# Six, and at a layer's end six or ten more, constant matmuls on TensorE in a four-layer sparse graph network

**Profile.** The page is one execution under the profiler, slowest core; times in us unless marked ns, Lnnn a source line. Parts: engine busy times, 40 slices in busy tenths (PEclk is TensorE's granted clock), DMA queues, the critical chain, the costliest instruction groups (busy, mean ns, idle before and its releaser), DMA issues.

```text
span 2264.3 us, 40197 instructions
## 1 busy us (share of the span) xinstructions
PE 1608.9 (71%) x12173; PEld 1339.2 (59%) x12236; DVE 1606.5 (71%) x7023; ACT 1152.7 (51%) x2215; POOL 1367.0 (60%) x1420
## 2 busy tenths in 40 slices
PE   4757777776786547888886856654887875777765
PEld 3424454454454547777775756554877765777765
DVE  2768899998999755888865554544687876577775
ACT  4776777777775016556642212112555543555553
POOL 3033433433443677777755777777777777777773
PEclk9878887887877555666655555555565555555555
DMA  9999999999996121222211222222222222222211
GB/s 359 412 418 352 412 415 411 409 406 406 412 407 236 26 36 29 34 37 36 36 25 31 36 36 34 36 36 35 31 36 37 36 34 37 32 35 36 36 33 23
DMA packets 95060, 337.54 MB, mean 149 GB/s; under 512 B 27597, under 2 KB 39885, under 8 KB 61870
## 3 DMA queue, kind: packets, MB, share of 16 engines
q1 hardware_dynamic: 50688, 281.86, 30.7%
q0 software_dynamic: 43840, 48.49, 13.7%
q10 hardware_dynamic: 302, 4.55, 0.7%
HBM read 321.38 MB, written 13.40 MB: 148 GB/s over the span
## 4 chain that ended last, share of the span: by engine, by line
POOL 35%; DMA 16%; issue 16%; PE 14%; DVE 14%; ACT 5%; DVEq 0%; POOLq 0%; ACTq 0%; SPq 0%
POOL adjq L585 19%; POOL arena L585 15%; DMA adjq<-adj 14%; PE ps L816 8%; ACT arena L1035 2%; ACT arena L1064 2%; PE ps L661 2%; PE ps L757 1%; PE ps L675 1%; DVE arena L1419 1%; DVE arena L1573 1%; ACT arena L1047 1%; DMA adjq<-table,arena 1%; PE ps L796 1%; DMA table<-tab 1%
## 5 line engine op out<-in xcount | busy, mean ns | idle before, releaser
L585 POOL DMA_INDIRECT arena<-table,arena x682 | 680.0, 997 | 615.8 <-DVE arena L1451 291.0
L585 POOL DMA_INDIRECT adjq<-table,arena x688 | 669.3, 973 | 247.5 <-issue 207.2
L1035 ACT ACTIVATE arena<-adjq 128x2048 bf16<-128x2048 int32 x256 | 488.8, 1909 | 182.9 <-DMA adjq<-adj 168.1
L816 PE MATMUL ps<-adjq,arena 128*128 128x66 f32 x1968 | 427.2, 419 | 138.5 <-ACT arena L1064 81.8
L816 PEld LDWEIGHTS ps<-adjq,arena 128*128 128x128 f32 x1968 | 418.8, 329 | 146.3 <-ACT arena L1064 87.1
L816 PE MATMUL ps<-arena 128*128 128x66 f32 x1836 | 338.3, 372 | 89.6 <-ACT arena L1064 46.0
L816 PEld LDWEIGHTS ps<-arena 128*128 128x128 f32 x1836 | 331.4, 284 | 96.4 <-ACT arena L1064 49.6
L1560 DVE TENSOR_SCALAR arena<-arena 128x128 bf16<-128x128 bf16 x1536 | 374.5, 279 | 3.8 <-issue 3.7
L1064 ACT ACTIVATE arena<-arena 128x128 f32<-128x128 bf16 x1152 | 341.6, 387 | 4.5
L757 PE MATMUL ps<-arena 128*128 128x512 bf16 (+2 forms) x1729 | 304.6, 346 | 14.0 <-issue 13.4
L1047 ACT ACTIVATE arena<-ps 128x1024 bf16<-128x1024 bf16 (+1 forms) x150 | 140.5, 988 | 287.6 <-PE ps L881 285.1
(11 more groups left out here) (194 smaller groups left out, 2076.2 us busy)
## 6 DMA issues: line engine op xcount, KB each, us to landing
adjq<-adj SPq DMA_DIRECT2D x256, 1024.0 KB, 8.6
table<-tab SPq DMA_DIRECT2D x80, 138.0 KB, 3.0
adjq<-table,arena POOLq DMA_INDIRECT x688
arena<-table,arena POOLq DMA_INDIRECT x682
arena<-x_turned ACTq DMA_DIRECT2D x1, 2048.0 KB, 17.6
nodes<-x ACTq DMA_DIRECT2D x1, 2048.0 KB, 24.4
result<-nodes SPq DMA_DIRECT2D x16, 128.0 KB, 2.0
w<-weights ACTq DMA_DIRECT2D x1, 346.8 KB
```

The costliest lines, as they stand in the source:

```text
L585: pool.indirect_dma_start(feat_of(l, g, g % 4)[:, e, :], None, rows, bass.IndirectOffsetOnAxis(ap=idx[:, at:at + 1], axis=0)).then_inc(gat ...
L816: mm = pe.matmul(ps[:, 6, k * TC:(k + 1) * TC], row(j), edges(e), start=first, stop=last)
L1035: act.activation(ab[:, b, r * QC:(r + 1) * QC], adjq[:, r, :], ACT.Copy, accum_out=rs[:, bass.ds(t, 1), r]).then_inc(converted, 1)
```

**Timings so far.**

| what | value |
|---|---|
| median of 3 runs | 2266.63 us (2264.47 to 2272.19) |
| profiled execution, its span | 2266.06 us, 2264.3 us |
| GpSimd share of the chain that ended last | 35% |
| 850 to 1000 us (in layer 1): busy GpSimd, TensorE; granted clock | 114.35 us, 126.92 us; 0.63 |
| 1300 to 1450 us (in layer 2): the same | 113.74 us, 95.81 us; 0.50 |
| 2050 to 2264 us (in layer 4): the same | 138.13 us, 146.10 us; 0.55 |
| the last piece of 46 sum matmuls on the chain, from 2243.91 us | 10.09 us |
| the last gather on the chain (DMA), from 2230.45 us | 3.52 us |

**Reference program.**

```
def gat(h):                              # block 0 (twice), 2 and 3
    Wh = h @ W
    e = leaky_relu(Wh @ a1 [:, None] + Wh @ a2 [None, :])
    att = softmax(where(adj > 0, e, -big), axis=1)
    return att @ Wh                      # elu in blocks 0 and 3
def mean(x):                             # block 1
    x1 = (adj == 1) @ x / degree
    return concat([x1, x], 1) @ weight + bias
x = layernorm(x + block(x, adj))         # for the four blocks in turn
```

**Change tried.** In layers 1, 3 and 4 each group gets six matmuls of a constant 128x128 matrix with a constant 128x512 bf16 matrix into PSUM bank 0, ahead of its sums. Where the last groups of layers 1, 2 and 3 drain, six more stand at the head of the turn NGR + 1 (the second after the last group's sums), and in layer 1 ten more at the head of the turn after it. Nobody reads what they write.

```diff
+                def constant_matmuls(n):
+                    for _ in range(n):
+                        pe.matmul(ps[:, banks[0], :], identb, sid[:, 0:4, :].rearrange("p b c -> p (b c)"), start=True, stop=True)
+
                 def turn_of(g, i, f):
                     b = f % 2
                     last_products = l == 1 and isinstance(g, int) and g >= NGR - 1
+                    if isinstance(g, int) and g == NGR + 1:
+                        constant_matmuls(6)
+                    if last_products and g == NGR + 2:
+                        constant_matmuls(10)
                     if last_products and g == NGR + 1:
                         turn(2, g - 2, b, Sparse)
                         product(2, g - 2, b, Sparse)
...
                     if follows:
                         product(AFTER[l][0], g - 2, b, Sparse)
+                    if gat and has(g):
+                        for _ in range(6):
+                            pe.matmul(ps[:, banks[0], :], identb, sid[:, 0:4, :].rearrange("p b c -> p (b c)"), start=True, stop=True)
                     if has(g):
                         if not gat:
                             pe.wait_ge(gathered[b], all_gathered(l, i))
```

**Forecast.** It took GpSimd to bound the kernel behind layer 0, with only drains able to pay: 7 us from turns and products, 5 from last sums, perhaps 1 in layer 4, 13 at best, cut to 9; 2257.5 us, between 2247 and 2267.

**Outcome.** About level: a run takes 0.38% less time than it did.

The kernel after takes 2261.69 us (median of 14 runs), the kernel before 2269.11 us beside it (14 runs): the ratio is 0.9962, with a 95% interval of 0.9954 to 0.9970, so 7.4 us by the medians. The profiled execution after has a span of 2258.9 us (2264.3 us before), and the mean granted clock of TensorE is 0.673 (0.645 before).

The account below looks back on a forecast made before the run.

Parts of the forecast that it names:

- GpSimd sets the pace behind layer 0; a faster TensorE gains nothing in mid-layer.: Behind layer 0: a group's gathers take about 21 us, TensorE about 18 us; gain in mid-layer nothing, only drains can pay.
- the six waits that it counted: GpSimd's waits for data between 700 and 2264 us, placed at the borders of layers, 69.3 us in all.
- Turns and products in the drains give back 7 us.: Drains of layers 1 to 3: a high clock gives back about 1.8 us per turn and product, 7 us in all.
- this loss: Layer 1's drain: the ten matmuls ahead of the last turn, in 1.30 us of idle time, may take 2 us back.
- two pairs: Layer 1's drain: two pairs of a turn and a product, each giving back about 1.8 us.
- The share of layer 2's end: Drain of layer 2: one pair of a turn and a product, giving back about 1.8 us of the 7 us.
- The last group's sums give 1.8 us in each of layers 1, 3 and 4.: Last groups of layers 1, 3 and 4: sums of 10.09 us shorten by 1.8 us each, limited by ScalarE; 5 us.
- Six constants fit into a group's slack.: Groups in mid-layer: six constant matmuls, about 2.1 us, fit the slack, much of it where TensorE waits for ScalarE's rows.

**Why the prediction was right about the time and wrong about the place.**

The time was forecast at 2257.5 us, about 9 us faster; measured were 7.4 us, 2261.69 against 2269.11 us (ratio 0.9962, 0.9954 to 0.9970). The account behind it was wrong in its first step: the gain came from the body of layer 1, which the sum put at nothing. That the number came near is luck.

**The main cause.** The end of layer 1 came when TensorE was done, not when GpSimd was. TensorE starts the layer late: its slot values of the first group, the first work that it does on the gathered rows, began 26 us after the group's last gather was issued. Its groups were a little shorter than the gathers of one (20.7 us apart from the 4th to the 15th, against 21.8 us), but 16 groups were too few to catch up. In a group of mid-layer TensorE waited some 2.4 us for ScalarE's scaled rows and then did its 46 sums in about 10 us, at the low clock. The six constant matmuls mostly fill 1.46 us of that wait, the first 22 of the sums then take about 130 ns each in place of 211 ns, and TensorE catches up with the gathers before the layer ends. This is the last gather of the 15th group and the start of the same group's slot values, first before, then after (timelines of GpSimd and TensorE):

```profile
1127.06 1.02 POOL L585 DMA_INDIRECT adjq<-table,arena  x1 [0.30 <-issue]
1138.21 1.13 PE L796 MATMUL ps<-arena 128*128 128x48 bf16 x23
```

```profile
1127.55 0.94 POOL L585 DMA_INDIRECT adjq<-table,arena  x1 [0.30 <-issue]
1132.24 1.10 PE L796 MATMUL ps<-arena 128*128 128x48 bf16 x23 [3.28 <-DVE arena L1604]
```

The lag is 11.2 us before and 4.7 us after, and after it is TensorE that waits. The time from the layer's first work on TensorE to its last sums fell from 342.07 to 335.50 us. With the six matmuls in layer 1 alone, and none elsewhere, the kernel took 2259.19 us against 2269.81 us before (ratio 0.9953, 0.9938 to 0.9968), so this accounts for the whole gain. With all the constants cut to 8 columns, which take 0.30 us in place of 1.46 us, it took 2270.11 us (1.0005, 0.9996 to 1.0014): the gain hangs on the clock. The granted clock in the body of layer 1 is 0.64 before, 0.73 after, 0.70 with the six in this layer alone and 0.64 with 8 columns.

The Trainium skill, page "TensorE: Matmul & The Clock Gate", section "What's actually happening", says that "the default state is throttled, and activity releases the throttle". This case's trace agrees in the first sums of a group: they take 211 ns each after an idle wait, and about 130 ns, at a granted clock of 1.00, after a wait that constants had filled in part. In the last 24 sums of the group the clock fell to 0.50, with TensorE at work.

**"GpSimd sets the pace behind layer 0; a faster TensorE gains nothing in mid-layer."** This step failed for layer 1. It was drawn from GpSimd having no wait inside a layer, and from TensorE needing about 18 us of a group's 21 us. (Of the six waits that it counted at the layers' borders, two, 30.3 us, stand inside layer 0, whose last gather is at 793 us.) TensorE's groups were indeed the shorter ones; what was left out is the lag with which it starts the layer. With four buffers for its gathers GpSimd can run ahead of TensorE, and the debt then appears as a wait at the layer's border: 17.97 us at the first gather of layer 2, a row that was read as part of the drain. The chain of the layer's body would have told it: the sums on TensorE have 42.0% of it, and no gather has a large share. The mean busy share (127 of 150 us) hid that most of the rest of TensorE's time was waiting for ScalarE in its own chain. For layers 2, 3 and 4 the step holds. In layer 3 TensorE starts 22 us behind, but in the kernel before it has caught up by the 13th group (4.1 us). This is the chain of the kernel before in the body of layer 3 (1590 to 1880 us):

```profile
by line: POOL adjq L585 41.5%; POOL arena L585 34.0%; issue 23.3%; DMA adjq<-table,arena 1.2%; DVE arena L1593 0.3%; POOLq L601 0.2%; POOLq L614 0.0%; DVEq L1590 0.0%; POOLq L619 0.0%
```

Gathers and the pauses between them are 98.8% of it, and over 99% of the chains in the bodies of layers 2 and 4. In the kernel with the six but no drain constants, the six raised the clock in layer 3 from 0.59 to 0.69 and shortened next to nothing: the stretch from GpSimd's 29th gather of layer 2 (the first that needs the last three groups of the table) to its 29th of layer 4 took 701.75 us before and 701.51 us then. In the whole change it was 699.41 us, and the wait ahead of that gather of layer 4 fell from 4.63 to 0.75 us. The time does not show this: the gathers of layer 4 alone differ by as much between single executions (312.7 to 315.3 us from the 29th to the last in the six kernels).

The page "Perfetto Trace Analysis" of the Trainium skill says, under "Optimization Strategy", that the most-contended engine can change between regimes of a kernel. The two chains, of layer 1 and of layer 3, agree.

**"Turns and products in the drains give back 7 us."** Not shown, and in layer 1 the opposite. One turn and one product there did fall from 1.47 and 2.10 us to 0.92 and 1.16 us. But the ten constants ahead of them took 4.47 us, where 1.30 us was idle before, so that the stretch from the last sums to the last product grew from 25.56 to 27.51 us; with the drain constants left out and the six kept it is 25.81 us. The prediction had put this loss at 2 us and the gain at 3.6 us, two pairs. In layer 3 the stretch shrank by 0.8 us (1900.03 to 1911.72 us before, 1893.74 to 1904.61 us after). The share of layer 2's end could not count: no gather of layer 3 waited for the table, neither before nor after. With the drain constants alone the kernel took 2267.66 us against 2269.81 us (0.9988, 0.9979 to 0.9997), and its drain of layer 1 was no shorter (26.33 us, 25.56 us before), nor that of layer 3 (11.69 us in both); what makes these 2 us stays open.

**"The last group's sums give 1.8 us in each of layers 1, 3 and 4."** The size was not the same in all three. In layer 1 the sums of the last group went from 10.08 to 8.89 us. ScalarE held the last 36 of them up for only 0.42 us, and they took 7.14 us, 198 ns each, at a granted clock of 0.59. In layer 3 the last group went from 19.07 us, counted from its first matmul to its last sum, to 16.65 us. In layer 4, which ends the kernel, the sums took 10.09 us before and 10.10 us after. There the six constants took 2.72 us, at the low clock, and the clock had not risen when the sums began.

**"Six constants fit into a group's slack."** Right where the clock was high: they were put at 2.1 us, and take 1.46 us there, within waits of 2 us and more. At the low clock they take 2.77 us. In the last group of layer 3 that was more than the wait of 2.01 us, and the sums began without a pause; but all 46 then took 6.06 us in place of 10.08 us.

**What to carry to other kernels.**

An engine that never waits inside a stage may only be running ahead into buffers. Before calling it the bottleneck, follow the chain of that stage alone, measure how far behind it the next engine starts and ends the stage, and ask whether a long wait at the stage's border is the debt of that engine. Where TensorE idles a few microseconds in each round and then does its longest work at the low clock, constant matmuls in that wait can pay, provided that the round is on the chain. Ahead of a short piece of critical work, the last turn and product of layer 1, ten constants cost more than the clock gave back.

**What the runs showed of the hardware.**

TensorE's clock could be at its high level for the products just ahead of a wait and at the low level for the sums behind it. In one group of layer 1 before, 8 products took 1.08 us (1.97 us elsewhere), and the granted clock was 1.00 over them and over the wait of 2.36 us; it fell 0.8 us after the sums had begun and was 0.50 over the rest of them. Filling 1.46 us of such a wait kept it at 1.00 for the first 22 sums or so. The last 24 of the group took 4.58 us, 191 ns each: the clock fell to 0.50 about 1 us after they began, while TensorE was summing. And the effect is not sure: the same six constants in the last group of layer 4 took 2.72 us and left all 46 sums at 10.10 us, at a clock of 0.50 for both, while in the kernel without the drain constants the first 22 sums of that group took 1.41 and 1.55 us for 10 and 12, at 0.97.
